# A compressed interaction network on one core: another order for the opening

**Profile.** How to read it: one execution, slowest core, us unless ns; L and a number is a source line. 1 busy time by engine, 2 the same in 40 slices (tenths; PEclk the granted TensorE clock), 3 DMA queues, 4 the chain that set the end, 5 groups by cost and what they waited for, 6 DMA issues and landing times. The chain is left out here.

```text
span 2013.7 us, 34490 instructions
## 1 busy us (share of the span) xinstructions
PE 1963.1 (97%) x8452; PEld 1543.7 (77%) x8452; DVE 1708.1 (85%) x5753; ACT 1554.4 (77%) x5326; POOL 1719.8 (85%) x1410
## 2 busy tenths in 40 slices
PE   4999999999999999999999999999999999999997
PEld 2777777777777777777777777777777777777786
DVE  5888888888888888888888888888888888888887
ACT  3777778777777778787778777787877777877887
POOL 1989888889888888888898888898888988888986
PEclk9999999999999999999999999999999999999999
DMA  7110111101111101111101111011111011110100
GB/s 195 38 37 7 40 40 39 38 20 24 40 40 38 38 5 41 40 40 37 22 22 40 40 38 38 6 40 40 40 38 26 18 40 40 38 39 6 39 2 2
DMA packets 52284, 71.09 MB, mean 35 GB/s; under 512 B 16353, under 2 KB 22098, under 8 KB 52082
## 3 DMA queue, kind: packets, MB, share of 16 engines
q1 hardware_dynamic: 52082, 68.89, 14.5%
HBM read 67.30 MB, written 1.57 MB: 34 GB/s over the span
## 5 line engine op out<-in xcount | busy, mean ns | idle before, releaser
L349 ACT ACTIVATE products<-inner,xrow 128x128 f32<-128x128 f32 x4992 | 1419.6, 377 | 406.1 <-PE inner L630 365.6
L501 DVE SCALAR_TENSOR_TENSOR part<-inner,xrow,part 128x128 f32<-128x128 f32 x4608 | 1284.7, 341 | 197.8 <-PE inner L630 193.9
L628 PE MATMUL inner<-wh,ph 128*128 128x512 f32 (+1 forms) x2560 | 1089.2, 425 | 13.7 <-DVE part L501 9.8
L253 POOL TENSOR_TENSOR wide<-wide,products 128x512 f32<-128x512 f32 (+1 forms) x768 | 944.2, 1248 | 61.2 <-ACT products L349 54.8
L630 PE MATMUL inner<-wh,pl 128*128 128x512 f32 (+1 forms) x2560 | 987.7, 386 | 0.0
L629 PE MATMUL inner<-wl,ph 128*128 128x512 f32 (+1 forms) x2560 | 987.5, 386 | 0.0
L628 PEld LDWEIGHTS inner<-wh,ph 128*128 128x128 f32 x2560 | 481.0, 188 | 173.0 <-DVE part L501 42.6
L629 PEld LDWEIGHTS inner<-wl,ph 128*128 128x128 f32 x2560 | 482.1, 188 | 132.4 <-issue 52.2
L630 PEld LDWEIGHTS inner<-wh,pl 128*128 128x128 f32 x2560 | 480.9, 188 | 93.3
L253 POOL TENSOR_TENSOR wide<-products 128x512 f32<-128x512 f32 x256 | 331.1, 1298 | 173.0 <-ACT products L349 170.6
L240 POOL TENSOR_TENSOR x<-x,xa 117x512 f32<-117x512 f32 (+1 forms) x220 | 282.6, 1303 | 41.0 <-DMA x<-x 41.0
(11 more groups left out here) (33 smaller groups left out, 449.8 us busy)
## 6 DMA issues: line engine op xcount, KB each, us to landing
x<-x SPq DMA_DIRECT2D x64, 546.0 KB
x<-x SPq DMA_DIRECT2D x32, 468.0 KB
xa<-x SPq DMA_DIRECT2D x32, 234.0 KB
ws<-w SPq DMA_DIRECT2D x8, 512.0 KB, 14.6
xrow<-xr SPq DMA_DIRECT2D x32, 78.0 KB, 1.9
out<-outb SPq DMA_DIRECT2D x96, 16.0 KB, 1.4
ws<-w SPq DMA_DIRECT2D x2, 448.0 KB, 14.1
w0s<-w0a SPq DMA_DIRECT2D x1, 351.0 KB
```

The costliest lines, as they stand in the source:

```text
L253: nc.gpsimd.tensor_tensor(sum_, before, products[:, (pair * GROUPS + g) % PRODUCT_SLOTS, cols], ALU.add).then_inc(adds, 1)
L349: ins = nc.scalar.activation(products[:, num % PRODUCT_SLOTS, cols], inner[POOL][num % ACT_SLOTS][:, cols], ACT.Copy, scale=xrow[i % 2][:, ...
L501: ins = nc.vector.scalar_tensor_tensor(to, source, scalar, sum_, ALU.mult, ALU.add)
L628: nc.tensor.matmul(to, ph[k][:, rows], high, start=True, stop=False)
```

**Starting point.**

| what | value |
| --- | --- |
| time, median of 3 runs (lowest to highest) | 2014.74 us (2013.81 to 2015.44) |
| the profiled execution's own time | 2015.47 us |
| its span in the profile | 2013.7 us |
| TensorE matmuls busy | 1963.1 us (97%) |
| GpSimd busy | 1719.8 us (85%) |
| VectorE busy | 1708.1 us (85%) |
| ScalarE busy | 1554.4 us (77%) |
| mean DMA rate | 35 GB/s |

**Computes.**

```python
def _cin_forward(x, ws, bs):
    b, m, D = x.shape                       # 1024, 39, 16
    prev = x
    logit = []
    for k in range(len(ws)):
        h = prev.shape[1]                   # 39, 128, 128
        z = jnp.einsum('bmd,bhd->bdmh', x, prev).reshape(b, D, m * h)
        t = jnp.einsum('bdc,co->bdo', z, ws[k]) + bs[k]
        t = jnp.transpose(t, (0, 2, 1))
        norm = jnp.sqrt(jnp.sum(t * t, axis=(-2, -1), keepdims=True))
        t = t / norm
        logit.append(t)
        prev = t
    return jnp.sum(jnp.concatenate(logit, axis=1), axis=-1)
```

**Modification.**

- The first tile's x is loaded in two parts (three of the seven shifts, then four), with the unshifted x in three loads of 39 rows instead of one that reads each row three times. Nothing else is issued until all of x has landed; the bias and identity loads go to ScalarE's queue. w1 follows, then the second tile's x, then w2.
- All seven products of the first tile are made by VectorE; GpSimd made the last three.
- ScalarE loads its table by a root on a spare column, and rounds w1 in parts between the steps of the norm and in the first turns; VectorE makes the low parts of w1, and the column sum, partly in the first tile. The parts of w2 are later in that tile.
- The second tile's products and layer 0 are later in the first tile.
- TensorE multiplies `ones` by `ones` in its waits (46, 10, 8 and 14 times).

```diff
-Z0_FIRST = 4
+Z0_FIRST = K0
+X0_HALF = 3
+WARM_UPS = (46, 10, 8, 14)
 LAYER0_AT = [5, 7, 9, 12, 17, 18, 21]
+LAYER0_FIRST_AT = [15, 16, 17, 18, 19, 20, 21]
-ROUND2_AT = [2, 4, 6, 8, 10]
+ROUND_FIRST_AT, ROUND2_AT = {1: 3, 3: 4}, [8, 10, 12, 14, 17]
+Z0_FIRST_AT = {8: (0, 1), 10: (2, 3), 12: (4,), 14: (5,), 16: (6,)}
-LOW2_AT = [14, 22, 28, 38, 66]
+LOW2_AT = [36, 44, 52, 60, 72]
+LOW_FIRST_AT, COLUMNS_FIRST_AT = {2: 2, 10: 3, 18: 4}, 6
...
+            def load_xa(i, done):
                 for r in range(PER_K):
+                    sp.dma_start(xa[r * FIELDS:(r + 1) * FIELDS, :],
+                                 bass.AP(x2.tensor, i * ROWS, [[NROWS, FIELDS], [1, ROWS]])).then_inc(done, 16)
+
+            def load_x0(i, first, last, done):
+                for r in range(PER_K):
+                    n = min(last, len(range(r, SHIFTS, PER_K))) - first
+                    sp.dma_start(x0[r * FIELDS:(r + 1) * FIELDS, first:first + n, :],
+                                 bass.AP(x2.tensor, (r + first * PER_K) * NROWS + i * ROWS,
+                                         [[NROWS, FIELDS], [PER_K * NROWS, n], [1, ROWS]])).then_inc(done, 16)
...
-            load_x0(0)
-            for k, b in enumerate((b0, b1, b2)):
-                sp.dma_start(bias[:, k:k + 1], b.rearrange("(o a) -> o a", a=1)).then_inc(bias_loaded, 16)
+            load_xa(0, x0_first)
+            load_x0(0, 0, X0_HALF, x0_first)
+            load_x0(0, X0_HALF, K0, x0_loaded)
...
+            sp.wait_ge(x0_loaded, X0_REST)
             load_weights(0, w1)
             load_xrow(0)
-            sp.dma_start(identity[:], eye).then_inc(identity_loaded, 16)
+            sp.wait_ge(acc0_ready, 1)
+            load_x(1)
             load_weights(1, w2)
             load_xrow(1)
-            sp.wait_ge(acc0_ready, 1)
-            load_x0(1)
             store(0, 0)
...
-            pool.wait_ge(x0_loaded, X0_DMAS)
-            for j in range(Z0_FIRST, K0):
-                product0(j, z0_ready)
...
+            for k, b in enumerate((b0, b1, b2)):
+                nc.scalar.dma_start(bias[:, k:k + 1], b.rearrange("(o a) -> o a", a=1)).then_inc(bias_loaded, 16)
+            nc.scalar.dma_start(identity[:], eye).then_inc(identity_loaded, 16)
+            act.wait_ge(ones_set, 1)
+            nc.scalar.activation(spare[:], ones[:, 0:1], ACT.Sqrt)
             act.wait_ge(bias_loaded, 48)
-            for n in range(len(PARTS)):
-                round_weights(0, n)
             square0(0)
+            round_weights(0, 0)
             square_root(0)
+            round_weights(0, 1)
             high0(0)
+            round_weights(0, 2)
...
+                    if i == 0 and n in ROUND_FIRST_AT:
+                        round_weights(0, ROUND_FIRST_AT[n])
...
-            dve.wait_ge(x0_loaded, X0_DMAS)
+            dve.wait_ge(x0_first, X0_DMAS)
             for j in range(Z0_FIRST):
+                if j == X0_HALF:
+                    dve.wait_ge(x0_loaded, X0_REST)
...
-            for n in range(len(PARTS)):
-                low_weights(0, n)
             square_sum(0, 0)
+            low_weights(0, 0)
             for n in range(CHAIN):
                 norm_step(n, 0)
             divide(0)
             low0(0)
-            column_sum(0, 0)
+            low_weights(0, 1)
...
+                if i == 0 and n in LOW_FIRST_AT:
+                    low_weights(0, LOW_FIRST_AT[n])
+                if i == 0 and n == COLUMNS_FIRST_AT:
+                    column_sum(0, 0)
...
+            def warm_up(count):
+
+                for n in range(count):
+                    nc.tensor.matmul(inner[DVE][0][:, 0:128], ones[:], ones[:], start=True, stop=True)
+
             pe.wait_ge(ones_set, 1)
+            warm_up(WARM_UPS[0])
             pe.wait_ge(w0_summed, 2)
             for j in range(K0):
+                if j == X0_HALF:
+                    warm_up(WARM_UPS[1])
                 layer0(0, j)
+            warm_up(WARM_UPS[2])
             feature_sum(0)
+            warm_up(WARM_UPS[3])
```

More of the change, by code:

```diff
@@ L86, in cin @@
         ones = sb("ones", [128, 128])
+        spare = sb("spare", [128, 1])
         ssq = sb("ssq", [128, 3, TB])
@@ L101, in cin @@
         PART_OF = [n for n, (a, b) in enumerate(PARTS) for _ in range(a, b)]
+        x0_first = sem("x0_first")
         x0_loaded = sem("x0_loaded")
@@ L161, in span @@
             return slice(ks[0], ks[-1] + 1)
-        X0_DMAS = (1 + PER_K) * 16
+        X0_DMAS = 2 * PER_K * 16
+        X0_REST = PER_K * 16
         block = ctx.enter_context(nc.Block())
@@ L168, in _, with load_x @@
         def _(sp):
[L169 to L172, removed]
+            def load_xa(i, done):
                 for r in range(PER_K):
[L174 to L177, removed]
+                    sp.dma_start(xa[r * FIELDS:(r + 1) * FIELDS, :],
[6 more added lines that the diff above has]
+                                         [[NROWS, FIELDS], [PER_K * NROWS, n], [1, ROWS]])).then_inc(done, 16)
+            def load_x(i):
+                load_xa(i, x0_loaded)
+                load_x0(i, 0, K0, x0_loaded)
             def load_xrow(i):
@@ L225, in _ @@
                     sp.wait_ge(acc0_ready, i + 2)
-                    load_x0(i + 2)
+                    load_x(i + 2)
                 if i + 1 < TILES:
@@ L287, in _ @@
                         n = v * GROUPS + g
-                        if n in Z0_AT and i + 1 < TILES:
-                            pool.wait_ge(x0_loaded, (i + 2) * X0_DMAS)
-                            for j in Z0_AT[n]:
+                        z0_at = Z0_AT if i > 0 else Z0_FIRST_AT
+                        if n in z0_at and i + 1 < TILES:
+                            pool.wait_ge(x0_loaded, X0_REST + (i + 1) * X0_DMAS)
+                            for j in z0_at[n]:
                                 product0(j, z0_ready)
@@ L649, in _ @@
                             feature_sum(i + 1)
-                        if n in LAYER0_AT and i + 1 < TILES:
-                            layer0(i + 1, LAYER0_AT.index(n))
+                        layer0_at = LAYER0_AT if i > 0 else LAYER0_FIRST_AT
+                        if n in layer0_at and i + 1 < TILES:
+                            layer0(i + 1, layer0_at.index(n))
             turn(TILES - 1, 2)
```

**Effect.** The kernel needs nearly the same time, 0.49% less.

| what | before | after |
| --- | --- | --- |
| median | 2015.44 us (5 runs) | 2005.59 us (5 runs, 2005.21 to 2006.24) |
| span of the profiled execution (its own time) | 2013.7 us (2015.47) | 2004.0 us (2006.24) |
| first inner matmul starts | 37.79 us | 28.94 us |
| first tile's `scale` on VectorE starts | 117.2 us | 107.6 us |

The ratio of after to before is 0.9951, with a 95% interval of 0.994 to 0.9962: the kernel is about 9.9 us faster.

A forecast was written before the change was run, and what follows sets the result against it. TensorE, busy nearly always from 42 us, sets the end, so the inner products' start and the first tile's loss decide. Gain 12 us, plus 2 for clock, less 1.5: 12.5 us faster, 2002 us, range 1997 to 2008.

The forecast's parts named there:

- x lands at about 16 us: Opening loads: x's 1.8 MB at 190 GB/s need 9.4 us, begun near 6.5 us, against 21.61 us before.
- A product alone takes 0.64 us: VectorE in the opening: a product of x without GpSimd beside it takes 0.64 us, the last four ending near 18.6 us.
- Layer 0 ends 0.9 us behind the last product: TensorE in the opening: the last four products end near 18.6 us and layer 0 near 19.5 us.
- The norm chain takes as long as before: After layer 0: the 6.3 us chain reaches 25.8 us; a faster feature sum and a w1 low part, 1.1 us each, about cancel.
- Full clock is worth 2 us: TensorE at the inner start: granted 0.54 for 4.2 us before; kept at full clock by matmuls on ones, it gains 2 us.
- The first tile loses 1.5 us to the moved work: VectorE in the first tile: three low parts and a column sum add 4 us, slots absorb some, 1.5 us charged.
- GpSimd's share of the products: Opening: four VectorE products take 5.72 us beside GpSimd's; alone, a product should take 0.64 us.
- the layer 0 term: Opening: layer 0 ends near 19.5 us, in place of 31.45 us, from sooner x and products made without GpSimd beside them.
- The way to a slower kernel: Opening: x still at 21.6 us, w1 near 30 us delays ScalarE's root, first tile loses 5 us: 2017 us; slower given 0.02.

**Why the prediction was right in its direction and its gain a quarter too high.**

The main cause is that the inner matmuls of the first tile start 8.85 us sooner (28.94 us in place of 37.79). Two things bring that: x's sooner and staged landing, and w1's rounding and low parts moved from ahead of the norm to behind its steps. With both load changes undone, the inner matmuls started at 34.10 us and the median was 2012.1 us against the changed kernel's 2005.59; the kernel before took 2016.25 us beside it. With the rounding put back ahead of the norm they started at 34.77 us, and it was 2010.8 us, where the kernel before took 2015.81. So with either of them undone, about 4 to 5 of the 9.9 us were left. The staging counts too: with the first product waiting for all of x (and the ten middle matmuls on ones moved ahead of layer 0), the start was 32.10 us and the median 2009.1 us. The new loads alone, in the kernel before, brought the start to 36.75 us only and the median to 2013.1 us, against 2016.25.

The measured 2005.59 us lies inside the range of 1997 to 2008 us, 3.6 us above the likeliest time of 2002 us. The forecast was 12.5 us in its sum, taken from 2014.74 us; the profile shows 9.7 us and the medians 9.9 us, from 2015.44. Step by step:

- **x lands at about 16 us.** It landed at 17.51 us. In the five profiles with these loads it landed at 17.05 to 17.68 us, 9.2 to 9.8 us behind the moment when the w0 operands were in, so 9.4 us for x was sized well. (The slice from 33 us, which the forecast took in with its rates of 164 to 229 GB/s, shows 93; they begin at 34.5 us.) But that moment was taken from the kernel before (6.65 us), and now it came at 7.33 to 8.31 us. Why was not tried by itself; with only the new loads in the kernel before it came at 7.56 us.
- **A product alone takes 0.64 us.** It took 0.62 us (2.49 us for four).
- **Layer 0 ends 0.9 us behind the last product.** This is the step that failed most: it ended 2.7 us behind it (22.68 us, where the last product was ready at 20.0). Four of these matmuls take 3.60 us on TensorE at full clock, 0.90 us each, more than VectorE's 0.62 us for a product, so TensorE sets the pace and falls behind. It also began late: the first operand of the last four was ready at about 18.1 us, but the ten matmuls on ones held TensorE until 19.08 us. Where w1 was issued right behind x, the second half of x came 1.70 us later and these ten were out of the way; there layer 0 ended 1.95 us behind the last product (23.65 against 19.21 + 2.49). So about 1 us of the miss is the pace, and 0.7 us the ten on ones. The kernel before already showed such a tail: there layer 0 ended 4.12 us behind VectorE's last product (31.45 against 21.61 + 5.72).
- **The norm chain takes as long as before.** 6.26 us against 6.34: right in its sum, but not by its parts, which is luck. The low part of w1 between its steps cost 0.45 us and not 1.1 (the reciprocal began at 25.35 us, its root being done at 24.87). The sum over features was not faster: from the end of the sum of squares to the root it took 0.50 us in both kernels. What gave the time back is that the sum of squares no longer waits for the low parts of w1: it began 0.03 us behind the square (23.50 against 22.78 + 0.69), and 0.62 us before (32.80 against 31.49 + 0.69).
- **Full clock is worth 2 us.** Without any matmuls on ones the granted clock was 0.50, the lower of its two levels, from 28 to 32 us, the first tile took 1.5 us longer from its start, and the span grew by 1.9 us (the medians by 1.6): close. The Trainium skill, page "TensorE: Matmul & The Clock Gate", section "What's actually happening", says that the lower clock is the default and activity releases the higher one; this run agrees, with 0.50 behind idle time and 1.00 in the kernel that fills it.
- **The first tile loses 1.5 us to the moved work.** With three low parts and two roundings out of it, and the column sum still in it, the tile took 77.1 us from its start to its `scale` in place of 78.7: about 1.5 us. Without any matmuls on ones, so with a low clock at the start as before, it took 80.2 us against 79.4 in the kernel before: all that was moved, the later second tile and w2 included, cost 0.8 us net. The later places of the second tile and of w2 were not tried alone.
- **GpSimd's share of the products.** The forecast put VectorE's freedom from GpSimd into the layer 0 term. With x in halves it hardly counts: three products given back to GpSimd moved layer 0's end by 0.29 us, and the time not at all.

So the miss of about 3 us is that of layer 0's end, 22.68 us where 19.5 us were forecast: 1.5 us from x's landing, most of it because x's turn came later, and 1.7 us from a TensorE tail that was sized as one matmul.

The way to a slower kernel was x landing no sooner and w1 holding ScalarE's root behind its rounding. Neither happened: the root came at 24.69 us, and the first rounding, at 23.37 us, waited for no load.

**What to carry to other kernels.**

When one feeder of a chain gets faster, size the next engine's own rate: a tail counted as one matmul was four in a row, because the matmuls took 0.90 us and the products 0.62 us. A sooner load helps only as far as the work behind it in program order can start; here the loads and the order of the rounding each left about half of the gain without the other. Matmuls that only hold the clock have a fixed count: they pay in a wait that is there, and stand in the way when their wait moves or when the clock has already fallen (with the rounding back ahead of the norm, 14 of them took 5.78 us in place of 3.37).

**What was not expected of the hardware.**

- A wait of TensorE can cost more than its length. With all of x awaited it idled 2.33 us ahead of layer 0, and the granted clock was 0.61 over the next stretch: seven matmuls took 7.95 us in place of 6.3. It need not: with w1 issued right behind x, TensorE idled 1.89 us ahead of layer 0 and the granted clock stayed at 1.00.
- The granted clock of the profile reads 1.00 in the opening of every run, also where the work was slow. Without matmuls on ones, layer 0's weight loads stood 0.85 us apart up to 17.50 us and 0.43 us apart from 20.05 us on, with 1.00 shown throughout. There the spacing of equal instructions tells more than the granted clock.
- How a load is cut counts as well as what shares its queue. With one load that reads each row three times, in place of three loads of 39 rows, the DMA engines' busy share fell to 0.2 and less for 3.8 us while x was awaited.
- Rows of 2 KB of x moved at 150 to 200 GB/s with the DMA engines busy for 0.8 to 0.9 of the time, w1 right behind it at about 400 GB/s. Why was not tried.
- VectorE's four products took 5.72 us beside three of GpSimd's: 1.76 us each for those made beside GpSimd's (1.71 us each), 0.69 us for the last. Alone, four took 2.49 us.
